# Moving the weighted values to the projection by one DMA a head, with a stepped stationary read

## The chip, the cores and the metric

The kernel runs on the 8 cores of one Trainium2 chip, one program on all of them with different data. Cores 0 to 3 are on one die, 4 to 7 on the other. The metric is the device time of the slowest core in microseconds. The kernel before took 182.94 us (median of 3 runs, 182.08 to 183.43).

## What is computed

One transformer layer on x of shape (4, 1024, 128): attention with 16 heads of 64, a projection, a residual and a layer norm, then a mixture of 16 experts (top 2) with a shared expert, a residual and a layer norm. The part that matters here is the join between attention and projection:

```python
att = jax.nn.softmax(scores, axis=-1) / scale
z = jnp.einsum('bhst,bhtd->bhsd', att, v)
z = z.reshape(b, s, h * dh)
return z @ proj
```

The reshape does not bring the heads back beside each other. z has the shape (batch, head, token, 64) and is read as rows of 1024, so one head's 1024 tokens of 64 values become 64 rows, each of 16 tokens in a line. With token t = 16 r + 2 q + o, output row r of the head is the sum over eight q of (the 128 values of the two tokens o = 0, 1) times rows 128 q to 128 q + 127 of proj.

## The kernel before

Each core takes one batch and one half of the heads: 8 heads in 4 pairs (n = 0 to 3), a pair being 128 output rows. Programs for the five engines and SP are written by hand, each in its own order, and meet at semaphores only; there is no scheduler.

For each pair, 16 turns of scores, softmax, transposes of the probabilities and weighted values (`weighted_values`, L606) follow one another; the 256 tokens of a step m = 0 to 3 land in PSUM as `ps_z`, with the 64 values of the first head on partitions 0 to 63 and those of the second on 64 to 127, and the tokens along the columns. ScalarE copies them out (`take_z`, L819) to `zt`. There are two `zt`: for pairs 0 and 2 a tile of its own, for pairs 1 and 3 a part of `pt`, so these moves bear the name `zs<-pt`. In the copy ScalarE sorts the tokens: `zt` has first the parity o, then q, then the row r.

When the four copies of a pair are done (`z_done`), SP issues four DMAs (`move_z`, L287), one for each head and parity: from the 64 partitions of the head to the 64 partitions of the parity in `zs`, 128 KB each, in pieces of 256 bytes. For the last pair, ScalarE itself issues the two of parity 1, right behind its last copy, and then goes on with the silus of the experts (L849). SP's program has the moves of pair n between the swaps of the heads (`swap_heads`, kq<-qk, L310) of pairs n + 1 and n + 2.

TensorE projects (`project_out`, L618) in turn 27, 43 and 59 for the first three pairs, and for the last one amid the experts of the first 256 tokens: eight matmuls in f32 (each is two weight loads and two matmuls in the profile), whose stationary operand is `zs[:, q]` and whose moving operand is row block q of the projection, `pw`. It waits for all moves of the pair (`z_moved`). VectorE then adds the residual (L946) and the norm begins.

Behind ScalarE's last silus stand VectorE's products (`gated`, L1034, and `weighted`, L1041, which multiplies with the routing weights that TensorE spreads by L690 into two banks); TensorE's down projections (L707) wait for these.

Of the kernel before, what the change touches and what calls it, by code (L numbers as in the profile page):

```python
# [25 lines left out]
P = 128  # L26
BANK = 512
B, S, E = 4, 1024, 128
H, DH = 16, 64
HALVES = CORES // B  # L30
NPAIR = H // 2 // HALVES
T_OUT = NPAIR * P
HCOLS = NPAIR * P
HP = H // 2
# [84 lines left out]
def at_least(engine, semaphore, value):  # L119

    if value > 0:
        engine.wait_ge(semaphore, value)
# [8 lines left out]
def layer(nc, d, out):  # L131
    with ExitStack() as ctx:
        def sb(name, shape, dt=F32):
            return ctx.enter_context(nc.sbuf_tensor(name, shape, dt))

        def ps(name, shape):
            return ctx.enter_context(nc.psum_tensor(name, shape, F32))

        def sem(name):
            return ctx.enter_context(nc.semaphore(name))  # L140
# [14 lines left out]
        pw = sb("pw", [P, HP, E])  # L155
# [17 lines left out]
        rinv = sb("rinv", [P, 2, RING])  # L173
        pt = sb("pt", [P, 2, 2, QT, 2, P])
        zt = [sb("zt", [P, 2, BANK]), pt[:, :, 0, QT - 2:QT].rearrange("p h k i q -> p h (k i q)")]
        zs = sb("zs", [P, HP, 2, DH])
        ident = sb("ident", [P, P])
        hide = sb("hide", [P, 2, 2, P], BF16)
        identb, maskb = hide[:, 0, 0], hide[:, 0, 1]
# [38 lines left out]
        ps_m = ps("ps_m", [P, BANK])  # L218
        ps_z = ps("ps_z", [P, BANK])
# [20 lines left out]
        pv_done, z_done, z_moved = sem("pv_done"), sem("z_done"), sem("z_moved")  # L240
# [42 lines left out]
        def down_bank(t):  # L283
            return ps_t[:, t, 0:E]

        def move_z(engine, n, head, odd):
            engine.dma_start(zs[odd * DH:(odd + 1) * DH, :, head, :],  # L287
                             zt[n % 2][head * DH:(head + 1) * DH, odd]
                             .rearrange("p (q r) -> p q r", r=DH)).then_inc(z_moved, 16)

        with nc.Block() as block:
            @block.sync
            def _(sp):

                sp.dma_start(wqk_raw[:, :, 0:P], d["w_qk"][:, :, 0:P]).then_inc(w0_in, 16)
                sp.dma_start(xraw[:, BANK:S], d["xT"][:, BANK:S]).then_inc(x_in1, 16)
                sp.dma_start(wv_raw[:, :], d["w_v"]).then_inc(wv_in, 16)
                sp.dma_start(bv[:, :], d["b_v"]).then_inc(bv_in, 16)
                sp.dma_start(wqk_raw[:, :, P:HCOLS], d["w_qk"][:, :, P:HCOLS]).then_inc(wqk_in, 16)

                def swap_heads(n, chunk):

                    if n > 1:
                        sp.wait_ge(scores_done, 2 * QT * (n - 1) + 2 * HALF + 1)
                    sp.wait_ge(m_freed, M_OF["qk", n, 2 * chunk + 1] + 1)
                    cols = slice(chunk * BANK, (chunk + 1) * BANK)
                    kinds = slice(1 - chunk, 2)
                    for h in range(2):
                        own, other = slice(h * DH, (h + 1) * DH), slice((1 - h) * DH, (2 - h) * DH)
                        sp.dma_start(kq[other, n % 2, :, kinds, cols].bitcast(F32),  # L310
                                     qk[own, n % 2, :, kinds, cols].bitcast(F32)).then_inc(swapped, 16)

                swap_heads(0, 0)
                swap_heads(0, 1)

                sp.dma_start(pw[:, :, :], d["proj"]).then_inc(pw_in, 16)
                sp.dma_start(x_tok[:, :, :], d["x_tok"].rearrange("(n p) e -> p n e", p=P)).then_inc(late_in, 16)
                sp.dma_start(gw[:, :], d["gate_w"]).then_inc(late_in, 16)
                sp.dma_start(wd[:, 0:ROUTED, :], d["w_down"]).then_inc(late_in, 16)
                sp.dma_start(wd[:, ROUTED, :], d["ws_down"]).then_inc(late_in, 16)  # L320

                sp.wait_ge(wv_split, 1)
                sp.wait_ge(wqk_split, 1)
                sp.wait_ge(lo_split, 4)
                for i in range(2):
                    sp.dma_start(wgu_raw[:, i, 0:ROUTED, :], d["w_gate_up"][i]).then_inc(wgu_in, 16)
                    sp.dma_start(wgu_raw[:, i, ROUTED, :], d["ws_gate_up"][i]).then_inc(wgu_in, 16)
                swap_heads(1, 0)
                swap_heads(1, 1)
                for n in range(NPAIR):  # L330


                    sp.wait_ge(z_done, (n + 1) * MT)
                    if n > 0:
                        sp.wait_ge(m_filled, M_OF["out", n - 1] + 1)
                    for head in range(2):
                        for odd in range(2 if n < NPAIR - 1 else 1):
                            move_z(sp, n, head, odd)
                    if n + 2 < NPAIR:
                        swap_heads(n + 2, 0)  # L340
                        swap_heads(n + 2, 1)
                for t in range(NPAIR):
                    sp.wait_ge(ob_done, t + 1)
                    sp.dma_start(out[t * P:(t + 1) * P, :], ob[:, t, :]).then_inc(stored, 16)
                sp.wait_ge(stored, NPAIR * 16)
# [124 lines left out]
            def _(pe):  # L470
# [140 lines left out]
                        last.then_inc(pv_done, 1)  # L611

                def project_out(n):
                    pe.wait_ge(z_moved, (n + 1) * 64)
                    if n == 0:
                        pe.wait_ge(pw_in, 16)
                    for q in range(HP):
                        last = nc.tensor.matmul(ps_m[:, 0:E], zs[:, q].rearrange("p h r -> p (h r)"), pw[:, q, :],  # L618
                                                start=q == 0, stop=q == HP - 1)
                    last.then_inc(m_filled, 1)  # L620

# [21 lines left out]
                def shared(use):  # L643

                    if use == ("qk", 1, 0):
                        pe.wait_ge(m_freed, M_OF["v", QT - 1])
                    elif use[0] != "v":
                        pe.wait_ge(m_freed, M_OF[use])
                    elif use[1] >= 2:
                        pe.wait_ge(m_freed, M_OF[use] - 1)  # L650
                    {"qk": project, "v": values, "out": project_out, "xT": transpose_rows, "logits": logits,
                     "wT": transpose_weights, "gu": early_gate_up}[use[0]](*use[1:])
# [133 lines left out]
            def _(act):  # L786
# [23 lines left out]
                def take_z(gm):  # L810

                    n, m = divmod(gm, MT)
                    act.wait_ge(pv_done, gm + 1)
                    if m == 0:
                        at_least(act, z_moved, (n - 1) * 64)
                    rows = 2 * P // H
                    dst = zt[n % 2][:, :, :].rearrange("p o (q i) -> p o q i", q=HP)[:, :, :, m * rows:(m + 1) * rows]
                    src = ps_z[:, 0:2 * P].rearrange("p (i q o) -> p o q i", q=HP, o=2)
                    nc.scalar.copy(dst, src).then_inc(z_done, 1)  # L819

                def rows_hi(n):
# [68 lines left out]
                silu(4)  # L890
                silu(5)
                take_z(GROUPS - 1)
                act.wait_ge(z_done, GROUPS)
                act.wait_ge(m_filled, M_OF["out", NPAIR - 2] + 1)
                for head in range(2):
                    move_z(act, NPAIR - 1, head, 1)
                for k in range(6, NT):
                    silu(k)
                nc.scalar.activation(warm[:, :], zeros[:, 0:2], ACT.Exp)
# [249 lines left out]
def build_program(shapes):  # L1149
    nc = bass.Bass("TRN2", target_bir_lowering=False)  # L1150
    inputs = {name: nc.dram_tensor(name, shape, F32, kind="ExternalInput").ap() for name, shape in shapes.items()}
    out = nc.dram_tensor("out", (T_OUT, E), F32, kind="ExternalOutput").ap()
    layer(nc, inputs, out)
    return nc
# [39 lines left out]
```

## Time and profile before

| | |
|---|---|
| runs shown | 182.94 us median, 182.08 to 183.43 |
| profiled execution | 181.71 us |
| its span on the slowest core (core 0) | 180.1 us |
| spans of the eight cores | 178.0 to 180.1 us |
| TensorE busy | 162.0 us, 90% |
| VectorE busy | 121.2 us, 67% |
| ScalarE busy | 104.6 us, 58% |
| GpSimd busy | 82.6 us, 46% |

PE is TensorE's matmuls, PEld its weight loads (they run beside the matmuls), DVE VectorE, ACT ScalarE, POOL GpSimd, SPq and ACTq the DMA issues of SP and ScalarE. A row of the timeline has the start, the duration of the merged group, engine, line, operation, tiles (out<-in), the count, and in brackets the idle time before it with what ended it. DMA issues don't count as busy. The granted clock is a share of TensorE's full speed of 2.4 GHz; 0.5 is 1.2 GHz. "To landing" is the time from the start of a DMA's issue to its last semaphore increment.

### The profile page before, as it was taken

To read this page: it belongs to the slowest core of one execution; us is meant where nothing else is said; L and a number is where in the kernel's file an instruction comes from. 1 tells how busy PE (TensorE), PEld (TensorE's weight loads), DVE (VectorE), ACT (ScalarE), POOL (GpSimd) and SP (SyncE) were. 2 spreads that over 40 slices of the span, in tenths; PEclk is the share of its full clock that TensorE was granted. 3 is DMA by queue.
4 is the path that set the end of the run, shared out by engine and by line. 5 is a ranking of instruction groups with operands and counts; after the bars stand their busy time and mean duration, and the time that the engine had idled before them with its cause. 6 is when DMAs were issued, how large, how long until landed. Compare 5 with 4: busy or idle time off the path is not lost.

```text
span 180.1 us, 5382 instructions; the slowest of 8 cores (178.0 to 180.1 us)
## 1 busy us (share of the span) xinstructions
PE 162.0 (90%) x1668; PEld 118.9 (66%) x1668; DVE 121.2 (67%) x316; ACT 104.6 (58%) x250; POOL 82.6 (46%) x126
## 2 busy tenths in 40 slices
PE   5679998999999899999989999999999996898790
PEld 2346576667567766765776666678677785797690
DVE  1488978886747688574778858576884615448853
ACT  3543488785758478665846866585698805026200
POOL 7499334443725345422443578979677000100303
PEclk9999999999999999999999999999999998799998
DMA  5849983203608000370720018040000004000000
GB/s 106 232 95 233 275 303 85 71 0 78 159 13 206 21 4 0 63 177 0 172 69 0 4 36 197 5 118 5 0 4 0 4 14 102 2 0 4 18 15 29
DMA packets 15323, 13.13 MB, mean 73 GB/s; under 512 B 9280, under 2 KB 11200, under 8 KB 15296
## 3 DMA queue, kind: packets, MB, share of 16 engines
q1 hardware_dynamic: 13952, 12.27, 27.4%
q10 hardware_dynamic: 1344, 0.53, 1.1%
q8 instruction: 14, 0.23, 0.5%
q14 instruction: 13, 0.11, 0.2%
HBM read 4.14 MB, written 0.26 MB: 24 GB/s over the span
## 4 chain that ended last, share of the span: by engine, by line
PE 76%; issue 6%; DVE 5%; ACT 4%; DMA 3%; POOL 2%; ACTq 1%; SPq 1%; POOLq 0%; DVEq 0%
PE ps_z L606 20%; PE ps_t L586 12%; PE ps_s L554 10%; PE ps_m L474 9%; PE ps_s L532 6%; PE ps_m L618 5%; PE ps_s L474 4%; PE ps_t L707 3%; DMA raw<-w_v 3%; ACT probs L806 2%; PE ps_s L517 2%; PE ps_z L474 1%; DVE negmax L932 1%; DVE qk L916 1%; POOL split L393 1%
## 5 line engine op out<-in xcount | busy, mean ns | idle before, releaser
L354 POOL TENSOR_SCALAR probs<-probs,rinv 128x128 f32<-128x128 f32 (+7 forms) x64 | 47.6, 747 | 53.4 <-DVE rinv L938 53.4
L932 DVE TENSOR_REDUCE negmax<-ps_s 128x1 f32<-128x128 f32 (+7 forms) x64 | 48.2, 753 | 13.0 <-PE ps_s L517 12.8
L806 ACT ACTIVATE probs<-ps_s,negmax 128x128 f32<-128x128 f32 (+7 forms) x64 | 47.7, 745 | 6.0 <-DVE negmax L932 5.1
L606 PE MATMUL ps_z<-pt,v 128*64 128x256 f32 (+1 forms) x320 | 38.4, 368 | 0.5 <-DVE pt L783 0.4
L781 ACT COPY pt<-ps_t 128x384 f32<-128x384 f32 (+5 forms) x48 | 23.0, 479 | 24.7 <-PE ps_t L586 24.5
L783 DVE COPY pt<-ps_t 128x384 f32<-128x384 f32 (+5 forms) x48 | 26.5, 553 | 13.9 <-PE ps_t L586 13.9
L586 PEld LDWEIGHTS ps_t<-ident,probs 64*128 64x128 f32 x576 | 23.6, 139 | 9.4 <-issue 8.1
L586 PE MATMUL ps_t<-ident,probs 64*128 64x64 f32 x576 | 28.9, 229 | 0.1
L554 PE MATMUL ps_s<-kq 64*128 64x320 f32 (+3 forms) x96 | 26.0, 376 | 1.9 <-ACT probs L806 1.8
L606 PEld LDWEIGHTS ps_z<-pt,v 128*64 128x64 f32 x320 | 20.9, 136 | 10.1 <-issue 1.8
L554 PE MATMUL ps_s<-qk 64*128 64x320 f32 (+3 forms) x96 | 26.2, 379 | 0.4 <-ACT probs L806 0.2
L441 POOL TENSOR_TENSOR veps<-mv,epst 128x1 f32<-128x1 f32 x8 | 1.5, 190 | 34.6 <-DVE mv L950 17.5
L554 PEld LDWEIGHTS ps_s<-kq 64*128 64x128 f32 x96 | 15.1, 186 | 3.0 <-issue 2.7
L554 PEld LDWEIGHTS ps_s<-qk 64*128 64x128 f32 x96 | 15.1, 186 | 2.7 <-issue 2.5
L474 PE MATMUL ps_m<-split 128*128 128x512 f32 x48 | 15.3, 427 | 0.9 <-POOL split L395 0.6
L532 PE MATMUL ps_s<-qk 64*128 64x128 f32 (+3 forms) x96 | 13.5, 346 | 0.8 <-DVE qk L916 0.6
L517 PE MATMUL ps_s<-hide 64*128 64x128 bf16 (+1 forms) x128 | 13.4, 208 | 0.0
L938 DVE RECIPROCAL rinv<-rowsum 128x1 f32<-128x1 f32 x64 | 10.0, 156 | 4.4 <-ACT probs L806 3.7
L474 PE MATMUL ps_s<-xn,split 128*128 128x256 f32 x84 | 12.1, 290 | 0.8 <-DVE probs L1034 0.8
L806 ACT ACTIVATION_READ_ACCUMULATOR probs<-ps_s,negmax 128x1 f32 x64 | 12.8, 200 | 0.0
L532 PEld LDWEIGHTS ps_s<-qk 64*128 64x128 f32 x96 | 8.8, 186 | 5.1 <-issue 4.7
L474 PEld LDWEIGHTS ps_s<-xn,split 128*128 128x128 f32 x84 | 10.6, 188 | 1.7 <-issue 1.5
(133 smaller groups left out, 209.3 us busy)
## 6 DMA issues: line engine op xcount, KB each, us to landing
kq<-qk SPq DMA_DIRECT2D x8, 512.0 KB, 6.2
kq<-qk SPq DMA_DIRECT2D x8, 256.0 KB, 3.6
raw<-w_gate_up SPq DMA_DIRECT2D x2, 512.0 KB, 7.3
zs<-zt SPq DMA_DIRECT2D x8, 128.0 KB, 2.4
zs<-pt SPq DMA_DIRECT2D x6, 128.0 KB, 2.4
pw<-proj SPq DMA_DIRECT2D x1, 512.0 KB, 7.7
wd<-w_down SPq DMA_DIRECT2D x1, 512.0 KB, 6.3
raw<-w_qk SPq DMA_DIRECT2D x1, 384.0 KB, 6.6
```

The costliest lines, as they stand in the source:

```text
L354: nc.gpsimd.tensor_scalar(row, row, rinv[:, h, g % RING:g % RING + 1], SCALE, ALU.mult, ALU.mult).then_inc(probs_done, 1)
L474: last = nc.tensor.matmul(bank, a[x], b[y], start=i == 0, stop=i == 2 and not open_end)
L517: last = nc.tensor.matmul(tile[:, first:P], hide[rows, version, 0, :], hide[rows, version, 1, first:P], start=False, stop=version == 1)
L532: nc.tensor.matmul(score_tile(g, h), x[rows[h], 0, qt * P:(qt + 1) * P], y[rows[h], 1, 0:w], start=i == 0, stop=False)
L554: nc.tensor.matmul(score_tile(g, h)[:, keys[s]], source[s][rows[s], x, 0, qt * P:(qt + 1) * P], source[s][rows[s], y, 1, keys[s]], start=i ...
L586: last = nc.tensor.transpose(ps_t[:, half, at:at + DH], probs[rows, head, g % RING, kt * P:(kt + 1) * P], ident[rows, rows])
L606: last = nc.tensor.matmul(ps_z[h * DH:(h + 1) * DH, i0 * P:2 * P], v[:, kt, cols], pt[:, h, gm % 2, kt, i0:2, :].rearrange("p i q -> p (i ...
L781: nc.scalar.copy(dst, src).then_inc(evac_act, 1)
L783: nc.vector.tensor_copy(dst, src).then_inc(evac_dve, 1)
L806: nc.scalar.activation(probs[:, h, g % RING, 0:w], score_tile(g, h), ACT.Exp, bias=negmax[:, h, g % RING:g % RING + 1], accum_out=rowsum[: ...
L932: nc.vector.tensor_reduce(negmax[:, h, g % RING:g % RING + 1], score_tile(g, h), AX.X, ALU.max, negate=True).then_inc(max_done, 1)
L938: nc.vector.reciprocal(rinv[:, h, g % RING:g % RING + 1], rowsum[:, h, g % RING:g % RING + 1]).then_inc(rinv_done, 1)
```

## The change

The copy keeps the tokens' order: `zt` now has the parity o and then t // 2, in runs of 128. One DMA a head takes the 64 partitions of the head, each with two rows of 512 values (2 KB), to 128 partitions: partition 2 d + o of `zs` gets the tokens of parity o, value d. So `zs` has for each head 512 columns in the order r, q, and the stationary operand of step q is every eighth column. The rows of the projection's weights are sorted on the host to match (d, o instead of o, d). `z_moved` counts 32 a pair instead of 64. Of the last pair, SP moves head 0 and ScalarE head 1.

```diff
-        zs = sb("zs", [P, HP, 2, DH])
+        zs = sb("zs", [P, 2 * HP * DH])
-        def move_z(engine, n, head, odd):
-            engine.dma_start(zs[odd * DH:(odd + 1) * DH, :, head, :],
-                             zt[n % 2][head * DH:(head + 1) * DH, odd]
-                             .rearrange("p (q r) -> p q r", r=DH)).then_inc(z_moved, 16)
+        def move_z(engine, n, head):
+            engine.dma_start(zs[:, head * HP * DH:(head + 1) * HP * DH], zt[n % 2][head * DH:(head + 1) * DH, :, :]).then_inc(z_moved, 16)
...
-                    for head in range(2):
-                        for odd in range(2 if n < NPAIR - 1 else 1):
-                            move_z(sp, n, head, odd)
+                    for head in range(2 if n < NPAIR - 1 else 1):
+                        move_z(sp, n, head)
...
-                    pe.wait_ge(z_moved, (n + 1) * 64)
+                    pe.wait_ge(z_moved, (n + 1) * 32)
...
-                        last = nc.tensor.matmul(ps_m[:, 0:E], zs[:, q].rearrange("p h r -> p (h r)"), pw[:, q, :],
+                        last = nc.tensor.matmul(ps_m[:, 0:E], zs[:, q:HP * P:HP], pw[:, q, :],
...
-                    rows = 2 * P // H
-                    dst = zt[n % 2][:, :, :].rearrange("p o (q i) -> p o q i", q=HP)[:, :, :, m * rows:(m + 1) * rows]
-                    src = ps_z[:, 0:2 * P].rearrange("p (i q o) -> p o q i", q=HP, o=2)
+                    dst = zt[n % 2][:, :, m * P:(m + 1) * P]
+                    src = ps_z[:, 0:2 * P].rearrange("p (i o) -> p o i", o=2)
...
-                for head in range(2):
-                    move_z(act, NPAIR - 1, head, 1)
+                move_z(act, NPAIR - 1, 1)
...
-        "proj": a["L0_attn_proj"].reshape(HP, P, E).transpose(1, 0, 2),
+        "proj": a["L0_attn_proj"].reshape(HP, 2, DH, E).transpose(2, 1, 0, 3).reshape(P, HP, E),
```

In SP's program, behind the swaps of the second pair, stood (each row a DMA with its line, tiles, shape and count):

```order
L287 DMA zs<-zt 64x8x64 x4
L310 DMA kq<-qk 64x2x512 x2
L310 DMA kq<-qk 64x4x512 x2
L287 DMA zs<-pt 64x8x64 x4
L310 DMA kq<-qk 64x2x512 x2
L310 DMA kq<-qk 64x4x512 x2
L287 DMA zs<-zt 64x8x64 x4
L287 DMA zs<-pt 64x8x64 x2
```

and now stand:

```order
L287 DMA zs<-zt 128x1x512 x2
L308 DMA kq<-qk 64x2x512 x2
L308 DMA kq<-qk 64x4x512 x2
L287 DMA zs<-pt 128x1x512 x2
L308 DMA kq<-qk 64x2x512 x2
L308 DMA kq<-qk 64x4x512 x2
L287 DMA zs<-zt 128x1x512 x2
L287 DMA zs<-pt 128x1x512
```

Nothing has moved past anything else; there are half as many moves, each of twice the bytes. In ScalarE's program, where the last pair ends, stood

```order
L849 ACTIVATE raw<-ps_s 128x256
L819 COPY pt<-ps_z 128x2x8x16
L287 DMA zs<-pt 64x8x64 x2
L849 ACTIVATE bv<-ps_s 128x256 x2
L849 ACTIVATE raw<-ps_s 128x256
L899 ACTIVATE warm<-zeros 128x2
```

and now stand

```order
L845 ACTIVATE raw<-ps_s 128x256
L815 COPY pt<-ps_z 128x2x128
L287 DMA zs<-pt 128x1x512
L845 ACTIVATE bv<-ps_s 128x256 x2
L845 ACTIVATE raw<-ps_s 128x256
L894 ACTIVATE warm<-zeros 128x2
```

One issue between the last copy and the silus is gone, and the copy has one level of its pattern less.

## Rows read from the trace of the kernel before

**Rows 1.** The page: span, busy time, and the chain that ended last, by engine.
```profile
span 180.1 us, 5382 instructions; the slowest of 8 cores (178.0 to 180.1 us)
PE 162.0 (90%) x1668; PEld 118.9 (66%) x1668; DVE 121.2 (67%) x316; ACT 104.6 (58%) x250; POOL 82.6 (46%) x126
...
PE 76%; issue 6%; DVE 5%; ACT 4%; DMA 3%; POOL 2%; ACTq 1%; SPq 1%; POOLq 0%; DVEq 0%
```

**Rows 2.** Timeline of core 0 at the first projection.
```profile
60.00 1.86 PEld L618 LDWEIGHTS ps_m<-pw,zs 128*128 128x128 f32 x16 [0.53 <-issue]
60.03 2.02 PE L618 MATMUL ps_m<-pw,zs 128*128 128x128 f32 x16 [0.41 <-DVE qk L916]
```

**Rows 3.** Moves of the first pair: ns min/median/max, first and last start us.
```profile
L287 SPq DMA_DIRECT2D zs<-zt x4: 591/646/667, 52.6 to 54.6; - x4
...
DMA to landing us min/median/max: 2.4/2.5/2.7
```

**Rows 4.** DMA rate of core 0 in 40 slices from 52 to 60 us.
```profile
GB/s 0 0 0 0 0 0 0 0 41 148 192 204 168 206 207 160 183 207 202 156 210 200 169 214 236 164 195 184 154 225 266 348 328 318 21 10 10 0 0 0
```

**Rows 5.** Timeline of core 0 around the last projection.
```profile
146.46 0.37 ACT L819 COPY pt<-ps_z 128x256 f32<-128x256 f32 x1 [2.48 <-PE ps_z L606]
...
146.97 1.57 ACTq L287 DMA_DIRECT2D zs<-pt  x2
...
148.69 0.66 ACT L849 ACTIVATE bv<-ps_s 128x256 f32<-128x256 f32 x2 [1.86 <-PE ps_s L474]
...
150.41 0.36 PE L690 MATMUL ps_s<-cT,sel 128*128 128x256 f32 x1 [1.72 <-DVE raw L1041]
...
151.27 3.19 PEld L618 LDWEIGHTS ps_m<-pw,zs 128*128 128x128 f32 x16
151.30 3.45 PE L618 MATMUL ps_m<-pw,zs 128*128 128x128 f32 x16
...
154.86 0.29 DVE L946 TENSOR_TENSOR x1pre<-ps_m,x_rows 128x128 f32<-128x128 f32 x1 [2.91 <-PE ps_m L618]
```

**Rows 6.** Moves of the last pair on core 0, columns as rows 3.
```profile
L287 ACTq DMA_DIRECT2D zs<-pt x2: 706/770/835, 147.0 to 147.7; - x2
...
DMA to landing us min/median/max: 2.4/3.1/3.4
```

**Rows 7.** DMA rate of core 0 in 40 slices from 146 to 151 us.
```profile
GB/s 0 0 0 0 0 0 0 0 0 0 0 0 0 0 0 0 0 33 172 211 201 203 199 215 182 178 174 178 244 281 291 287 281 287 289 223 68 0 0 0
```

**Rows 8.** Moves of the last pair on core 3, columns as rows 3.
```profile
L287 ACTq DMA_DIRECT2D zs<-pt x2: 685/696/707, 147.8 to 148.5; - x2
```

**Rows 9.** Timeline of core 3 at the last projection.
```profile
152.07 1.86 PEld L618 LDWEIGHTS ps_m<-pw,zs 128*128 128x128 f32 x16 [0.16 <-issue]
```

**Rows 10.** A stretch of core 0: us, five engines' busy time, clock, DMA.
```profile
151.30:154.80 3.50, 3.50 (x19) 3.50 (x19) 0.42 (x1) 0.00 (x0) 0.00 (x0) 0.55 0.00 0
```

**Rows 11.** Span and granted clock of core 3.
```profile
core 3: 179.4 us, clock 0.996
```

**Rows 12.** ScalarE's groups by form: busy us, mean ns of one, idle before.
```profile
L849 ACT ACTIVATE bv<-ps_s 128x256 f32<-128x256 f32 x9 | 3.2, 380 | 4.3 <-PE ps_s L474 4.2
...
L819 ACT COPY zt<-ps_z 128x256 f32<-128x256 f32 x8 | 3.0, 373 | 4.5 <-PE ps_z L606 4.3
```

**Rows 13.** Two kq moves of 256 KB, columns as rows 3.
```profile
L310 SPq DMA_DIRECT2D kq<-qk x2: 590/602/614, 55.4 to 56.0; - x2
...
DMA to landing us min/median/max: 3.2/3.5/3.8
```

**Rows 14.** Timeline of core 0 at the routing matmuls.
```profile
159.67 0.52 PEld L632 LDWEIGHTS ps_m<-gs,xn 128*128 128x128 f32 x4 [0.17 <-issue]
159.70 0.59 PE L632 MATMUL ps_m<-gs,xn 128*128 128x32 f32 x4
```

**Rows 15.** Weight loads of the transposes, by form, columns as rows 12.
```profile
L586 PEld LDWEIGHTS ps_t<-ident,probs 64*128 64x128 f32 x576 | 23.6, 139 | 9.4 <-issue 8.1
```

**Rows 16.** All weight loads of the projection, columns as rows 3.
```profile
L618 PEld LDWEIGHTS ps_m<-pw,zs x64: 186/192/338, 60.0 to 154.1; 128*128 128x128 f32 x64
```

More of the change, by code:

```diff
@@ L814, in take_z @@
                     if m == 0:
-                        at_least(act, z_moved, (n - 1) * 64)
-                    rows = 2 * P // H
-                    dst = zt[n % 2][:, :, :].rearrange("p o (q i) -> p o q i", q=HP)[:, :, :, m * rows:(m + 1) * rows]
-                    src = ps_z[:, 0:2 * P].rearrange("p (i q o) -> p o q i", q=HP, o=2)
+                        at_least(act, z_moved, (n - 1) * 32)
+                    dst = zt[n % 2][:, :, m * P:(m + 1) * P]
+                    src = ps_z[:, 0:2 * P].rearrange("p (i o) -> p o i", o=2)
                     nc.scalar.copy(dst, src).then_inc(z_done, 1)
```

## The prediction

> **What bounds the kernel now.** I read the page first [rows 1]: the span is 180.1 us, TensorE is busy for 90% of it, and the chain that ended last runs through TensorE for 76%. So in the long middle every microsecond added to TensorE's own work comes out at the end, and work of other engines is mostly hidden. The change touches three things: the DMAs that feed the projection, ScalarE's copy ahead of them, and the projection's weight loads. They matter at four places, one for each pair of heads.
>
> The first three projections are alike. The timeline of the one at 60.0 us [rows 2] has 16 loads in 1.86 us and 16 matmuls in 2.02 us, at full clock. The moves that it needs were issued from 52.6 to 54.6 us and landed within 2.7 us of issue [rows 3], so by about 57.3: DMA is 2.7 us early there, and TensorE's idle time ahead of the block is put down to other things.
>
> The fourth is different, and I read it row by row [rows 5]. The last copy out of PSUM starts at 146.46, then SP and ScalarE each issue two moves, ScalarE from 146.97. It is held by its two for 1.57 us, and only at 148.69 does it go on with the silu of L849. The view puts that idle time down to TensorE's L474, but the second issue lies in it until 148.5. Behind that silu stand VectorE's product of it and the one with the routing weights (L1041), which frees a bank, then TensorE's L690 at 150.41 (1.72 us idle, released by L1041), then the projection at 151.27. VectorE waits 2.91 us for the projection (L946), and the norm and the second half of the experts come behind. Whatever brings this block forward brings the end forward.
>
> Two things end almost together ahead of it. The four moves take up to 3.4 us to land [rows 6]; the last was issued at 147.7, so it landed at about 151.1, against 151.27 for the first load. On core 3 the last issue began at 148.5 [rows 8]; with the same 3.4 that is 151.9, and its projection began at 152.07 after a gap [rows 9]. So the landing is the last releaser, or within 0.2 us of it. Removing an issue from ScalarE alone buys nothing: the bytes must come earlier too.
>
> One more thing in that stretch: TensorE stood idle for those 1.72 us on core 0, and from 151.3 to 154.8 its granted clock was 0.55 in the mean, the lower of its two levels (1.2 GHz) for nearly all of it [rows 10]. There the loads of the projection took 3.19 us and the matmuls 3.45 [rows 5]; at full clock they take 1.86, on core 3 [rows 9] as in the first block [rows 2], and the matmuls 2.02. So the fall costs core 0 some 1.43 us. Core 0 spans 180.1 us [rows 1], core 3 179.4 [rows 11].
>
> **The change part by part.**
>
> *Copy out of PSUM (L819).* It now writes runs of 128 and reads PSUM in steps of two elements, where it read in steps of 16. The old form took 373 ns for 256 elements, the silu from PSUM of the same size with no step 380 [rows 12]. So a step costs ScalarE nothing that shows; I take 0.
>
> *Moves of the first three pairs.* Four issues of 128 KB become two of 256 KB, so SP is done some 1.3 us sooner. The nearest row for the new size in 2 KB rows is the pair of kq moves (256 KB each, two issues 0.6 us apart): landing 3.2 to 3.8 us after issue [rows 13]. From 52.6 that is 52.6 + 0.6 + 3.8 = 57.0, still 3.0 us early. Cost 0. The kq moves queued behind on SP start sooner; they are wanted only by the pair after next.
>
> *Issues of the last pair.* SP keeps one of two, ScalarE one of two. ScalarE's second issue began at 147.70 and took up to 0.84 us [rows 6], so L849 starts near 147.85 and the whole path down to the projection comes 0.84 us sooner: TensorE could reach it at 151.27 − 0.84 = 150.43.
>
> *Landing of the last pair.* The same 512 KB now go in 256 rows of 2 KB. The trace has no such transfer from both queues at once, so I bound it. Slow end: the kq pair, both landed 0.6 + 3.8 = 4.4 us after the first issue [rows 13], so at 146.97 + 4.4 = 151.37, and the projection at some 151.45: 0.2 us later than now. Fast end: the DMA row of this stretch [rows 7] has the first bytes at 148.2, the last at 150.6 and the landing at 151.1, so 0.5 us after the last byte. Its best slice is 291 GB/s, the best of the kq pair 348 [rows 4]; 524 KB at 348 GB/s is 1.5 us, so 148.2 + 1.5 + 0.5 = 150.2, ahead of TensorE. Between 151.37 and 150.2 I take the middle, 150.8: the projection at 150.9, a gain of 0.4 us. The middle, because the new moves have the row size and source halves of the kq pair, but write all 128 partitions and run from both halves at the same time.
>
> On this transfer the row shows two queues together reaching 291 GB/s [rows 7] where one queue in the first pair held about 200 [rows 4]. The Trainium skill, SBUF — State Buffer, section "Can I just issue two DMAs to hit both halves?", says two concurrent DMAs on the two partition halves came out only 6% faster than one. By that rule the transfer would run at about 212 GB/s, 2.5 us, and the landing would not move; the rows of this case lie above it.
>
> *The stepped load.* Each projection reads its stationary operand at a step of 8 elements (32 bytes) instead of 1. No row has a stepped load. What the rows do show is that these loads have no cover. The 16 loads follow each other at (1.86 − 0.19) / 15 = 0.111 us [rows 2]; the routing matmuls L632, with only 32 moving columns, also start their four loads (0.52 − 0.19) / 3 = 0.11 us apart [rows 14]. So the load sets the pace of L618, not the matmul, and what a load loses TensorE loses, 64 times. Lower bound: 0, no reason for a gain. Upper bound: each column needs a turn of its own, and the pace of a load doubles: 64 × 0.111 = 7.1 us. Which end? The transposes (L586) load as many columns of four bytes in 139 ns [rows 15] where the projection needs 192 at full clock [rows 16], so the read path can deliver contiguous columns faster than an ordinary f32 load takes them. A read that slows by up to a factor of two could then still keep up. I take 0, and keep both ends.
>
> **Sum.** Copy 0, first three moves 0, last landing −0.4 us, loads 0, clock unchanged. The profiled execution took 181.71 us (1.6 around its span), so 181.3; the median of the runs shown, 182.94, is 1.2 above that execution, so on its scale 182.5.
>
> **The rivals.**
>
> 1. *The loads get slower.* For it: nothing covers them [rows 2, 14], and three of the four blocks lie in the chain where TensorE is the bound. Against it: the faster loads of [rows 15]. Doubled, it costs 5.0 (if later waits on other engines absorb 30%) to 7.1 us, less the 0.4: 187.5 to 189.6. By a quarter or a half of the pace (28 or 56 ns a load) it costs 1.8 to 3.6: 184.3 to 186.1. The point from which it decides is 1.83 us (1%) + 0.4 over 64 loads, 35 ns a load. The Trainium skill, Advanced Engine Details and Errata, section SBUF Cachelines, has a rule that speaks for this rival: reads that stay in one 16-byte line go at full rate, and a new line with every access costs. By that rule a step of 32 bytes pays with each of the 128 columns, and the time is that of this rival; no row of this case shows a load that does so.
>
> 2. *The tail pays in full.* Landing at 150.2, projection at 150.45: −0.8. If TensorE's shorter pause also keeps the full clock on core 0 (1.43 us there), the slowest core is then core 3's kind: a further 0.65 [rows 11]. 182.94 − 0.8 − 0.65 = 181.5. For it: 291 to 348 GB/s were reached. Against: TensorE still pauses before its loads, in two pieces.
>
> 3. *The change does nothing, or the landing is late.* The kq row holds, the projection starts at 151.45 (+0.2), and a core of the later kind, such as core 3, falls to the lower clock (+1.43 − the 0.65 it lay ahead): 183.1 to 183.9.
>
> **How the numbers follow.** Forecast (gain of 0 to 0.8, no clock change): 0.45, its own range 182.1 to 183.0. Rival 2: 0.20, 181.2 to 182.1. Rival 3: 0.10, 183.0 to 183.9. Rival 1 in part: 0.08, 184.3 to 185.5 for most of it. Rival 1 doubled: 0.17, 187.5 to 189.6, left outside. The range is 181.2 to 185.5 and holds 0.83. About 1% is what a measurement of this kernel can tell from no change: under 181.1 lies only the edge of rival 2 (0.05); over 184.8 lie rival 1 doubled and most of its partial form (0.23); within 1% the rest (0.72).
>
> **What would show it.** In the changed profile: L618's loads still 192 ns and 0.111 us apart (right), or longer and wider (rival 1, readable from one block at full clock); ScalarE's silu 0.84 us behind the end of its single issue instead of two; the landing of the two last moves below 4.1 us after the first issue and the last projection starting near 150.9 relative to a copy at 146.46; the granted clock behind it. The prediction is wrong if the first three blocks take more than 2.02 us, or if the last block starts no sooner after the last copy than the 4.8 us of now.

## The result and the profile after

The changed kernel took 190.74 us (median; 182.51 for the kernel before beside it), ratio 1.0438 with a 95% interval of 1.0371 to 1.0504. It is slower by about 8.2 us. The forecast of 182.5 missed, and the time lies above the range's end of 185.5: rival 1 happened in its doubled form, and came out a little above the 187.5 to 189.6 given for it. One execution in which one die ran at a lower clock is left out.

The page of the changed kernel has the span, the busy times and the chain, as [rows 1]. L615 is now the projection.

```profile
span 189.0 us, 5374 instructions; the slowest of 8 cores (187.5 to 189.0 us)
PE 170.7 (90%) x1668; PEld 127.0 (67%) x1668; DVE 120.9 (64%) x316; ACT 104.5 (55%) x250; POOL 82.7 (44%) x126
...
PE 78%; DMA 5%; issue 5%; DVE 5%; ACT 4%; POOL 1%; POOLq 0%; DVEq 0%; ACTq 0%
```

TensorE is busy 8.7 us longer on the slowest core (core 2, where it was core 0) with the same 1668 matmuls and loads; the other engines' times are as before. The projection's own groups, in the view of the tile `zs` (ns min/median/max, first and last start), say where it went; [rows 16] has the loads of before.

```profile
L615 PEld LDWEIGHTS ps_m<-pw,zs x64: 312/336/341, 61.7 to 162.8; 128*128 128x128 f32 x64
L615 PE MATMUL ps_m<-pw,zs x64: 401/403/504, 61.7 to 162.9; 128*128 128x128 f32 x64
```

A load takes 336 ns where it took 192. The timeline of core 2, the slowest, at the first and at the third projection answers to [rows 2]:

```profile
61.67 3.91 PEld L615 LDWEIGHTS ps_m<-pw,zs 128*128 128x128 f32 x16 [0.54 <-issue]
61.70 4.17 PE L615 MATMUL ps_m<-pw,zs 128*128 128x128 f32 x16 [0.42 <-DVE qk L911]
...
129.60 3.89 PEld L615 LDWEIGHTS ps_m<-pw,zs 128*128 128x128 f32 x16
129.60 4.08 PE L615 MATMUL ps_m<-pw,zs 128*128 128x128 f32 x16
```

The pace is (3.89 − 0.336) / 15 = 0.237 us a load, where it was 0.111 [rows 2]. Over 64 loads that is 64 × 0.126 = 8.1 us, and the whole loss is 8.2. That the two agree so closely is partly luck: core 0 of before paid 1.43 us for a clock fall in its last block [rows 2, 5, 10], and core 2 now pays for another one, after its first block (last section).

It can also be followed along the core. From the start of the first block to the last copy out of PSUM the slowest core takes 154.56 − 61.67 = 92.9 us, where core 0 took 146.46 − 60.00 = 86.5 [rows 2, 5]: 6.4 longer. Three blocks account for 3 × (3.9 − 1.86) = 6.1 of it. The four cores whose clock doesn't fall in these blocks (1, 3, 5 and 6) take 92.4 to 92.5, so nothing in the middle absorbed any of it. The spans of the two cores are 8.9 us apart. Of the other 2.5, 1.7 lie ahead of the first block, where no stepped load stands: the cores start it between 59.4 and 60.8 us before and between 59.6 and 61.7 now, and with the same moves but a plain read, in the first run below, between 60.0 and 62.2. The last 0.8 come behind the last copy: the block itself is 2.0 longer than a plain one at full clock, but core 0 ran its own at the lower clock. The timeline of core 2 there answers to [rows 5]:

```profile
154.56 0.37 ACT L815 COPY pt<-ps_z 128x256 f32<-128x256 f32 x1 [2.33 <-PE ps_z L603]
155.05 0.53 SPq L287 DMA_DIRECT2D zs<-pt  x1
155.07 0.60 ACTq L287 DMA_DIRECT2D zs<-pt  x1
...
155.82 0.66 ACT L845 ACTIVATE bv<-ps_s 128x256 f32<-128x256 f32 x2 [0.89 <-PE ps_s L471]
...
157.54 0.36 PE L687 MATMUL ps_s<-cT,sel 128*128 128x256 f32 x1 [0.78 <-DVE raw L1036]
...
159.19 3.89 PEld L615 LDWEIGHTS ps_m<-pw,zs 128*128 128x128 f32 x16 [0.83 <-issue]
159.23 4.06 PE L615 MATMUL ps_m<-pw,zs 128*128 128x128 f32 x16 [0.66 <-DMA zs<-pt]
...
163.39 0.29 DVE L941 TENSOR_TENSOR x1pre<-ps_m,x_rows 128x128 f32<-128x128 f32 x1 [4.30 <-PE ps_m L615]
```

Measured from the copy's start, ScalarE's silu begins at 1.26 us (2.23 before) and TensorE's L687 at 2.98 (3.95 before): both 0.97 sooner. But the projection begins at 4.63, only 0.18 sooner than the 4.81 of before, because TensorE, which was ready 0.66 us earlier, now waits for the moves. VectorE then waits 4.30 us for the projection instead of 2.91.

The moves of that stretch, columns as [rows 3], and their DMA rate in 40 slices from 154 to 160 us:

```profile
L287 SPq DMA_DIRECT2D zs<-pt x1: 527/527/527, 155.1 to 155.1; - x1
L287 ACTq DMA_DIRECT2D zs<-pt x1: 600/600/600, 155.1 to 155.1; - x1
...
DMA to landing us min/median/max: 3.2/3.6/4.0
```

```profile
GB/s 0 0 0 0 0 0 0 0 0 0 0 0 0 0 55 177 218 191 191 218 205 164 164 150 273 355 382 382 328 41 0 0 0 0 0 0 0 0 0 0
```

The bytes pass from 156.1 to 158.5 us, 2.4 us as before [rows 7], although the rows are eight times as long and the last slices reach 382 GB/s.

### The profile page after: what moved, and what is told of

Same layout as the page of the kernel before. It is cut to its first block, busy times and chain, and to the rows that moved or that the text cites. A ratio compares the mean times of both kernels' runs of the same rounds, so it can differ in the third digit from the quotient of the medians.

```text
span 189.0 us, 5374 instructions; the slowest of 8 cores (187.5 to 189.0 us)
## 1 busy us (share of the span) xinstructions
PE 170.7 (90%) x1668; PEld 127.0 (67%) x1668; DVE 120.9 (64%) x316; ACT 104.5 (55%) x250; POOL 82.7 (44%) x126
## 4 chain that ended last, share of the span: by engine, by line
PE 78%; DMA 5%; issue 5%; DVE 5%; ACT 4%; POOL 1%; POOLq 0%; DVEq 0%; ACTq 0%
PE ps_z L603 19%; PE ps_t L583 11%; PE ps_s L551 10%; PE ps_m L615 9%; PE ps_m L471 9%; PE ps_s L529 5%; PE ps_s L471 4%; DMA raw<-w_qk 3%; PE ps_t L704 3%; ACT probs L803 2%; DMA zs<-pt 2%; PE ps_s L514 2%; DVE qk L911 2%; PE ps_z L471 1%; DVE negmax L927 1%
## 5 line engine op out<-in xcount | busy, mean ns | idle before, releaser
L615 PE MATMUL ps_m<-pw,zs 128*128 128x128 f32 x64 | 16.4, 415 | 1.4 <-DVE qk L911 0.7
L551 PEld LDWEIGHTS ps_s<-qk 64*128 64x128 f32 x96 | 15.3, 189 | 2.7 <-issue 2.5
L615 PEld LDWEIGHTS ps_m<-pw,zs 128*128 128x128 f32 x64 | 15.6, 335 | 1.9 <-issue 1.8
```

The lines of the kernel that those rows point to most:

```text
L551: nc.tensor.matmul(score_tile(g, h)[:, keys[s]], source[s][rows[s], x, 0, qt * P:(qt + 1) * P], source[s][rows[s], y, 1, keys[s]], start=i ...
L615: last = nc.tensor.matmul(ps_m[:, 0:E], zs[:, q:HP * P:HP], pw[:, q, :], start=q == 0, stop=q == HP - 1)
```

## The experiments

The theory was by then that the stepped read is the whole loss. The rival was that part of it comes from the new moves, or from the granted clock, which falls on several cores inside the longer blocks.

**The step taken away.** Everything of the changed kernel stays but the read pattern:

```diff
-zs[:, q:HP * P:HP]
+zs[:, q * P:(q + 1) * P]
```

> The changed kernel with one edit: the projection reads 128 columns of zs side by side instead of every eighth (so it multiplies other columns than it should; moves, copy and counts stay). Theory A, the stepped load is the whole loss: the loads go back from 336 ns and 0.237 us apart to 192 ns and 0.111, and the time to about 182.3 us (182.5 of before less the 0.2 that the last projection starts sooner after the last copy). Theory B, a part of the loss comes from the moves in 2 KB rows or from the clock falls in the first three blocks by themselves: 184.5 us or more.

Measured: 182.16 us, ratio to the kernel before 0.9974 (0.9934 to 1.0015). Its loads:

```profile
L615 PEld LDWEIGHTS ps_m<-pw,zs x64: 186/192/192, 62.2 to 155.0; 128*128 128x128 f32 x64
L615 PE MATMUL ps_m<-pw,zs x64: 275/275/377, 62.2 to 155.1; 128*128 128x128 f32 x64
```

They are 192 ns again, as [rows 16], and the matmuls 275; the eight cores' mean span is 179.8 us against 188.1 of the changed kernel, 8.3 apart, against the 64 × 0.126 = 8.1 worked out above. So the moves and the copy cost nothing that shows, and what they gain is too small to tell from no change.

**The step alone.** The kernel before, with its own moves, reads `zs` at a step of 8:

```diff
-zs[:, q].rearrange("p h r -> p (h r)")
+zs[:, :, :, :].rearrange("p q h r -> p (q h r)")[:, q:HP * P:HP]
```

> The kernel before with one edit: the projection reads every eighth column of zs (so it multiplies other columns than it should); moves and copy are the old ones. Theory A: 64 loads x 0.126 us = 8.1 us more, 190.6 us, as much as the whole change. Theory B: less than 6 us more, below 188.5 us.

Measured: 191.45 us, ratio 1.0495 (1.0418 to 1.0572).

```profile
L618 PEld LDWEIGHTS ps_m<-pw,zs x64: 312/336/340, 61.4 to 163.7; 128*128 128x128 f32 x64
```

The same 336 ns and the same loss with the old moves. Together the two runs settle it: the step is the cause, alone and whole. A small part of its price is paid by way of the clock, which falls inside some of the longer blocks; with the step gone these falls are gone too, and the last section has what they cost.

**How the price goes with the step.** In the changed kernel only the step of the read was made 2, 3 and 4 elements.

> The changed kernel with a step of 2 elements (8 bytes) in the projection's load instead of 8 (other columns than it should). If a load pays for each 16-byte line it opens: 64 lines instead of 128, at 1.85 ns a line 0.118 us, so loads 0.111 to 0.12 us apart and about 182.5 us. If it pays for any step above one: 0.237 us apart and about 190.5 us.

> The changed kernel with a step of 3 elements (12 bytes) in the projection's load (other columns than it should). 128 columns then touch 96 lines of 16 bytes. If each line opened takes 1.85 ns: 0.178 us apart, about 186.5 us. If a line needs two hits and a lone hit costs the same as a full line, the same; if a step costs by its size, some other value between 0.118 and 0.237.

> The changed kernel with a step of 4 elements (16 bytes) in the projection's load (other columns than it should). Step 2 left the loads 0.118 us apart, as 64 lines of 16 bytes at 1.85 ns give. If the line decides, step 4 opens 128 lines, as step 8 does: 0.237 us apart and about 190.5 us. If the distance in bytes decides, something between: 0.15 to 0.2 us, 185 to 188 us.

One execution each: 181.44, 186.38 and 189.72 us. A block of loads in each timeline, first with step 2, then 3, then 4:

```profile
124.45 1.96 PEld L615 LDWEIGHTS ps_m<-pw,zs 128*128 128x128 f32 x16
```

```profile
127.17 2.88 PEld L615 LDWEIGHTS ps_m<-pw,zs 128*128 128x128 f32 x16
```

```profile
128.94 3.81 PEld L615 LDWEIGHTS ps_m<-pw,zs 128*128 128x128 f32 x16
```

One load lasts 196, 263 and 329 ns in these kernels, so the pace is (1.96 − 0.20) / 15 = 0.118, (2.88 − 0.26) / 15 = 0.174 and (3.81 − 0.33) / 15 = 0.232 us, against 0.111 at step 1 and 0.237 at step 8. It grows up to a step of 4 elements, 16 bytes, and hardly after. The number of 16-byte pieces that 128 columns touch is 64, 96, 128 and 128 for steps 2, 3, 4 and 8; the pace divided by it is 1.84, 1.82, 1.81 and 1.85 ns. So for the steps measured, from 2 on, a load costs about 1.8 ns for each piece, and the step itself doesn't matter. The Trainium skill, Advanced Engine Details and Errata, section SBUF Cachelines, says that a 16-byte line needs at least two hits for its latency to be absorbed; the runs agree: two columns in a line cost 0.007 us a load (0.118 against 0.111), one column in a line 0.121 to 0.126.

**The step on the other operand.** The two operands of the projection were exchanged, so that `pw` is loaded and `zs` streams at a step of 8.

```diff
-zs[:, q:HP * P:HP], pw[:, q, :]
+pw[:, q, :], zs[:, q:HP * P:HP]
```

> The changed kernel with the operands of the projection exchanged: the weights (side by side) are stationary, and the eighth columns of zs are the moving operand (so the output is transposed and wrong). If only weight loads pay for a step, matmuls start 0.111 us apart and the time is about 182.3 us. If every read of TensorE pays for a new line and the moving columns are read twice for f32, as the 0.111 us pace of 128 columns would allow, 0.237 us or more apart: 190.5 us or more.

Measured: 190.03 us, one execution.

```profile
L615 PEld LDWEIGHTS ps_m<-zs,pw x64: 186/209/312, 61.7 to 162.5; 128*128 128x128 f32 x64
L615 PE MATMUL ps_m<-zs,pw x64: 411/412/477, 61.7 to 162.7; 128*128 128x128 f32 x64
...
129.49 3.98 PE L615 MATMUL ps_m<-zs,pw 128*128 128x128 f32 x16
```

The load is nearly as short as before (209 ns), and now the matmul is the long one: 412 ns, where the matmul with plain operands took 275. A block lasted 3.98 us, about 0.24 us a matmul. At a step of 8 the moving operand pays the same price (no other step was run on it), so exchanging the two is no way out.

**The moves kept, the step avoided.** The copy sorts the tokens as in the kernel before, so that for each head the 64 columns of a q lie together. As the two heads' columns are then apart, two matmuls of 64 rows take the place of one of 128:

```diff
+for head in range(2):
-    matmul(ps_m[:, 0:E], zs[:, q:HP * P:HP], pw[:, q, :], ...)
+    matmul(ps_m[head * DH:(head + 1) * DH, 0:E],
+           zs[:, (head * HP + q) * DH:(head * HP + q + 1) * DH], pw[:, q, :], ...)
```

> The whole layer, one DMA a head in 2 KB rows, but with the old order in the copy (parity, q, r), and the projection loads 64 columns side by side for each head (two matmuls of 64 output rows instead of one of 128). Theory A: loads of 64 columns take about 137 ns, a pair of them 0.11 us as in the weighted values, so the blocks take about 2.0 us again and the time is 182.0 to 182.5 us. Theory B: 184.5 us or more.

Measured: 181.89 us, ratio 0.9963 (0.9922 to 1.0004).

```profile
L616 PEld LDWEIGHTS ps_m<-pw,zs x128: 132/137/137, 62.7 to 155.0; 128*64 128x64 f32 x128
L616 PE MATMUL ps_m<-pw,zs x128: 272/273/323, 62.8 to 155.1; 128*64 128x128 f32 x128
...
153.42 1.76 PEld L616 LDWEIGHTS ps_m<-pw,zs 128*64 128x64 f32 x32 [0.83 <-issue]
```

Twice the instructions, but each load has half the columns; they follow each other at (1.76 − 0.137) / 31 = 0.052 us, so two take 0.104 where one took 0.111. So the one DMA a head can be had without the slow read. The projection still starts 4.62 to 4.68 us behind the last copy on every core, as in the changed kernel: the landing is what remains.

**An earlier landing, first form.** Of the last pair, the first three quarters are moved while the last one is still computed, and only 64 KB a head is left behind the last copy, issued by SP; ScalarE issues nothing. For this the last pair used the other `zt`:

```diff
-zt[n % 2]                       # pair 3, all four copies: the part of pt
+zt[0]                           # pair 3, all four copies
-at_least(act, z_moved, (n - 1) * 32)
+at_least(act, z_moved, (n - 1 if n < NPAIR - 1 else n) * 32)
```

> The whole layer, built on one DMA a head with loads of 64 columns side by side; of the last pair, the first three quarters of the tokens are moved as soon as they are copied, and only the last quarter (64 KB a head, both issued by SP, none by ScalarE) behind the last copy. In e3_by_head the last landing, 4.55 us after the last copy, set the start of the last projection (4.65 us behind the copy). If the landing is what is left there, it now lands 3.2 to 3.6 us after the copy and the projection starts 3.4 to 3.9 us behind it: 0.8 to 1.2 us less than e3_by_head, 180.7 to 181.1 us, ratio to before 0.990 to 0.994. If TensorE's own work or the vector products set it, no change from e3_by_head (181.9).

Measured: 183.33 us, ratio 1.0014 (0.9978 to 1.0049): no gain, a miss. The projection did start sooner, 3.56 to 3.65 us behind the last copy instead of 4.65. But the last copy came later: measured from the first block, by 1.2 us on three cores and by 2.6 on five, against the form by head (87.3 and 88.7 us for 86.1). Waits of core 3, the slowest, from 116 to 127 us (us in total, times, longest), and its granted clock in three of these microseconds (the column ahead of the last two; busy time of the five engines stands ahead of it):

```profile
ACT zt L839 <- DMA zs<-zt: 2.0, 1, 2.0
```

```profile
122.00:123.00 1.00, 0.00 (x0) 0.00 (x0) 0.00 (x0) 1.00 (x4) 0.85 (x2) 1.00 0.00 0
123.00:124.00 1.00, 0.74 (x8) 0.68 (x9) 0.40 (x3) 1.00 (x4) 0.68 (x2) 0.87 0.00 0
124.00:125.00 1.00, 1.00 (x22) 1.00 (x20) 0.52 (x1) 0.38 (x2) 0.39 (x1) 0.50 0.06 16
```

With the same `zt` for pairs 2 and 3, the first copy of pair 3 must wait until the moves of pair 2 have landed, and ScalarE stood 2.0 us. TensorE did nothing from 122 to 123 us and then worked at a clock of 0.50, 1.2 GHz. The same five of the eight cores, whose last copy is latest, show such a fall between 121 and 124 us. The gain at the tail was paid for thirty microseconds ahead of it.

**An earlier landing, second form.** The three early quarters stay in the part of `pt`, in four moves (one for each head and parity, `move_early`), and only the last quarter goes to the other `zt`, which is long free by then. SP issues all of these moves, ScalarE none:

```diff
+if m < MT - 1:
+    dst = zt[1][:, :, 0:384]...     # the first three quarters
+else:
+    dst = zt[0]...[:, 0:256]...     # the last quarter
```

> The form with two matmuls of 64 rows a step and consecutive columns (as in the run by head), but of the last pair the first three quarters stay in the tile that the pair used before (part of pt) and go early in four DMAs, one for each head and parity; only the last quarter (64 KB a head, 1 KB rows) is copied to the other zt and moved behind the last copy, both by SP. So the first copy of pair 3 no longer waits for the moves of pair 2. Theory (the gain of the earlier landing was given back by that wait): the idle time of ScalarE on DMA zs<-zt around 120 us is gone and with it the clock falls there; the last projection starts 3.5 to 3.7 us behind the last copy instead of 4.65, and the last copy is not later than in the run by head; so about 1.0 us less than that run, 0.990 to 0.994 of the kernel before. Rival (the end is set by something else than the landing, and the later copy was chance): as the run before it, 0.998 to 1.003.

> The same kernel as the run by head, timed again beside the early form so that the two can be compared on one chip. Expected 0.995 to 0.999 of the kernel before; loads 0.052 us apart, the last projection 4.6 to 4.7 us behind the last copy.

Measured, on one chip: 180.46 us, ratio 0.9885 (0.9836 to 0.9934), and 181.56 us, 0.9944 (0.9915 to 0.9974), for the form by head without the early moves. The timelines of core 6, the slowest in both, first with the early moves, then without:

```profile
148.13 0.37 ACT L842 COPY zt<-ps_z 128x256 f32<-128x256 f32 x1 [2.33 <-PE ps_z L621]
148.40 0.39 ACT L872 ACTIVATE bv<-ps_s 128x256 f32<-128x256 f32 x1
...
148.59 1.31 SPq L297 DMA_DIRECT2D zs<-zt  x2
...
151.75 1.97 PE L634 MATMUL ps_m<-pw,zs 128*64 128x128 f32 x32
```

```profile
148.02 0.37 ACT L818 COPY pt<-ps_z 128x256 f32<-128x256 f32 x1 [2.33 <-PE ps_z L603]
...
149.29 0.66 ACT L848 ACTIVATE bv<-ps_s 128x256 f32<-128x256 f32 x2 [0.89 <-PE ps_s L471]
...
152.70 1.97 PE L616 MATMUL ps_m<-pw,zs 128*64 128x128 f32 x32 [0.68 <-DMA zs<-pt]
```

The last copies are 0.1 us apart, and the projection comes 0.95 us sooner; the wait for the moves is gone, and so is the fall at 122 us on all eight cores. Not all of that is the landing: TensorE had waited 0.68 us for the moves, so an earlier landing alone could give no more than that. The rest goes with the issue that ScalarE no longer has: its silu begins 0.27 us behind the start of the copy, where it was 1.27, so the work that TensorE has ahead of the projection is done sooner. This division is worked out from the rows; no run makes one of the two changes alone. The medians differ by 1.1 us, and both kernels came out a little faster than was expected of them. This is the one kernel of the study whose median beats the kernel before by more than 1%: 1.15%, with an interval of 0.7 to 1.6.

## Why the prediction was wrong, point by point

- **The stepped load (the step that failed).** "I take 0" was wrong, the upper bound of 7.1 us was nearly the price: 8.1. The sign that the prediction named for it, a block of more than 2.02 us, is there from the first block on (4.05 to 4.17). What stood behind the 0 was that the transposes' loads show a faster read path [rows 15], so that a read slower by up to two could keep up. The slack is there: at step 2 a load touches twice as many 16-byte pieces and costs 0.007 us more. But at step 8 it touches four times as many (128 for 32), and the row could not tell what a piece costs, since all its reads were of neighbouring columns. A row at unit step bounds the price of bytes and nothing else. The Trainium skill's rule on lines of 16 bytes (Advanced Engine Details and Errata, SBUF Cachelines), cited beside rival 1, pointed the right way; the run without the step (182.16 us) and the step alone (191.45) show it.
- **Upper bound and rival 1.** The upper bound was too low as well: a doubled pace gave 7.1 where 8.1 was paid, since 0.237 is 2.13 times 0.111. And its lower end supposed that later waits absorb 30%: they absorbed nothing. The three blocks in the middle came out in full at the last copy (92.4 us for 86.4 on the cores without a clock fall there). The rival was given 0.17 and left outside the range; both were choices made on the strength of the argument above.
- **No cover.** Right: in a block at full clock the loads take 3.89 us for 1.86 and the matmuls 4.05 for 2.02 [rows 2], so what the loads lost, TensorE lost.
- **Copy, 0.** Right: 373 ns into `zt` [rows 12] and 375 into `pt`, where it was 373 and 374.
- **Moves of the first three pairs, 0.** Right as far as the runs tell it: without the step the time is that of before within the interval, and the projection's waits there are for VectorE's `qk`, as in [rows 2].
- **Issues of the last pair, 0.84 sooner.** Right: 0.97 for the silu and for L687; the projection would have started about 0.8 us sooner (0.66 of wait and 0.18) had the bytes been there.
- **Landing of the last pair, −0.4.** Too much: 0.18 on the slowest core, with the projection at 4.63 us behind the copy where 4.44 was forecast. The step mis-sized is the rate: 348 GB/s at the fast end, where 524 KB in 2.4 us are 218 GB/s in the mean. The 382 GB/s of the last slices are a peak that the whole transfer never had. The Trainium skill's rule on two concurrent DMAs (SBUF — State Buffer, "Can I just issue two DMAs to hit both halves?") stood beside it in the prediction with an estimate of about 212 GB/s and an unmoved landing; the mean agrees with it, the single slices lie above.
- **The clock unchanged.** It did change. In the changed kernel every core's clock fell inside a stepped block: on cores 0, 2, 4 and 7 in the first (on core 0 in the second too), on cores 1, 3, 5 and 6 in the last. The last section has the cost. In the first run and the form by head, which have a plain read, no core's profile shows a fall in a projection, where two cores of before had one in the last. How much of the 0.4 to 0.6% by which the form by head lies under the kernel before comes from there stays open: one profiled execution a run shows it, and none was made to tell it apart.

## What to carry to other kernels

A read pattern is not free because its bytes are: count how many 16-byte pieces of a partition one f32 operand of a matmul touches, and multiply by 1.8 ns (measured here for 128 columns, at steps of 2, 3, 4 and 8 in the load and of 8 in the moving operand). If that is more than the pace of the plain instruction (0.111 us here), the difference is paid with every instruction, on either operand; so sort in a copy that runs anyway, and let the matmul read neighbours. A transfer behind the last copy is shortened by sending what is ready earlier, but look at who waits for the buffer that it frees.

## What was not expected of the hardware

At a step of 8 the pace does not depend on the granted clock. Three parts from the first projection of core 2 in the changed kernel on (us, busy time of five engines with instructions, clock, DMA):

```profile
61.70:63.30 1.60, 1.60 (x7) 1.60 (x7) 1.16 (x3) 0.05 (x1) 0.24 (x1) 1.00 0.00 0
63.30:65.60 2.30, 2.30 (x11) 2.27 (x10) 0.00 (x0) 0.00 (x0) 0.67 (x1) 0.51 0.00 0
65.60:66.70 1.10, 1.10 (x14) 0.91 (x14) 0.00 (x0) 0.00 (x0) 0.00 (x0) 0.50 0.00 0
```

In the first the clock is 1.00, in the second it falls to 0.51, the lower level (1.2 GHz), while TensorE does nothing but these loads and matmuls. The block takes 3.91 us for its loads all the same, and 3.89 in the third projection, which ran without a fall. The plain block went from 1.86 to 3.19 us at the lower clock [rows 5]. So at this step what limits the load is not TensorE's own clock, and inside the block the fall is nearly free: the block's matmuls end after 4.17 instead of 4.08 us, and the longest matmul of the view above has 504 ns where the median is 403.

Behind the block it is not free, since the clock stays low in the third part, where TensorE is back at its other work. The first two blocks of core 1, whose clock did not fall there, and the second of core 2:

```profile
60.95 3.89 PEld L615 LDWEIGHTS ps_m<-pw,zs 128*128 128x128 f32 x16 [0.53 <-issue]
95.03 3.89 PEld L615 LDWEIGHTS ps_m<-pw,zs 128*128 128x128 f32 x16 [0.42 <-issue]
```

```profile
96.30 3.89 PEld L615 LDWEIGHTS ps_m<-pw,zs 128*128 128x128 f32 x16 [0.42 <-issue]
```

From block to block core 1 takes 34.08 us and core 2 96.30 − 61.67 = 34.63: the fall cost 0.55. Core 0, with two such falls, takes 93.9 us from the first block to the last copy, 1.5 more than the cores with none.

At a step of 3 the clock counts inside the block too. The last block of core 5 in that run, and the clock in most of it:

```profile
155.30 3.36 PEld L615 LDWEIGHTS ps_m<-pw,zs 128*128 128x128 f32 x16 [0.86 <-issue]
```

```profile
155.95:158.65 2.70, 2.70 (x15) 2.70 (x14) 0.00 (x0) 0.00 (x0) 0.00 (x0) 0.50 0.00 0
```

It takes 3.36 us for its loads where a block at full clock took 2.88. That fits the paces: a plain load at the lower clock takes (3.19 − 0.34) / 15 = 0.19 us [rows 5, 16], more than the 0.174 of this step and less than the 0.237 of a step of 8.
